# Six layer norms shared between VectorE and ScalarE, products behind the next chunk's transposes, a low-rank part over three bank pairs

## The chip, the cores and the metric

The kernel runs on one core of a Trainium2 chip. A core has TensorE (PE in the profile, with PEld for its weight loads), VectorE (DVE), ScalarE (ACT), GpSimd (POOL) and SyncE (SP), which here only issues DMAs. The metric is the device time of one execution in microseconds, lower is better. All times below are microseconds unless marked ns.

## The reference

A network of two layers with three blocks each, on x of 64 batches x 32 steps x 128 features (2048 tokens in float32). Before every block the tokens are layer normalised, and its result is added to x:

```python
def _layernorm(x, axis=-1, eps=1e-05):
    m = jnp.mean(x, axis=axis, keepdims=True)
    v = jnp.var(x, axis=axis, keepdims=True)
    return (x - m) / jnp.sqrt(v + eps)

x = x + xattn0(ctx, layernorm(x))        # stage A
x = x + scan0(layernorm(x))              # stage B: selective scan, ends in a layer norm of its own
x = x + ffn0(layernorm(x))               # stage C: quantised feed-forward with a depthwise convolution
x = x + xattn1(layernorm(x), ctx, mask)  # stage D: 16 heads
x = x + rwkv(layernorm(x))               # stage E
x = x + moe(layernorm(x))                # stage F: 8 experts, one per token
```

(The blocks' names and arguments are shortened here.) In stage E the low-rank part comes first, and the output is normalised again before it is projected:

```python
delta = shifted - x
xl = jnp.tanh((x + delta * xp_mu) @ xp_W1.T)     # 128 -> 160
x5 = jnp.einsum('blnr,hnr->blnh', xl, W2) + x_bias
```

## The kernel before

The 2048 tokens are 16 tiles of 128, and four chunks of four tiles (NC = 4, CH = 512 tokens). `x_tok` holds x with tokens on partitions; `xnT` holds the normalised and transposed tokens, features on partitions, which the products read. The stages run one after another; each engine has one program written out by hand, in which every instruction keeps its place, and semaphores (`wait_ge`, `then_inc`) order the engines among each other. An engine that waits holds up all that stands behind it in its own program.

**A layer norm** is four functions, one for an engine, called with the norm's number k (0 in A, 1 in B, 2 for the one at B's end, 3 in C, 4 in D, 5 in E, 6 for the one at E's end, 7 in F). `ln_dve` (L203) takes the statistics of the four chunks (L210, L213, L215), and after the last of them normalises all four chunks, 16 instructions at L220, counting up `ln_xn` once a chunk. `ln_pool` (L224) raises the variance to the power -1/2 on GpSimd, one instruction per chunk (L227). `ln_pe` (L230) transposes a chunk when it is normalised, four transposes into bank 6 or 7 (L238). `ln_act` (L241) copies the bank to `xnT` and counts up `ln_T` (L244); transposing chunk c waits for the copy of chunk c - 2. Norm 6 reads its tokens from PSUM banks 0 to 3, and its copy applies a weight and bias (L1598).

**Stage A** (L300 to L457). SyncE first loads x, the weights of A and the context of steps 0 to 3, then mask, constants and the remaining weights (2308 KB), and in its loop (L298) the context of step t + 4 (516 KB) when step t is done with its buffer. A step has scores (L338) that wait for the context, a maximum on VectorE (L436), an exponential on ScalarE, and transposes and products. Ahead of its steps VectorE waits until GpSimd has added the output bias to x (`a_biased`, L423) and for the last context rows (`a_last`).

**Stage B** (L603, `b_pe`). After all transposes there are, per chunk, a product for xs (L608) and one for z (L611); z of chunk c >= 2 reuses bank 4 or 5 and waits for ScalarE's Silu of chunk c - 2:

```python
                if c >= 2:
                    pe.wait_ge(sem("b_z"), c - 1)
```

ScalarE (`b_act`) copies the four transposed chunks, then does xs with its bias (L675) and the Silu (L678) chunk by chunk. Eight more products follow (L615, L619), then VectorE splits the result in three bfloat16 parts (L735), and the scan begins.

**Stage D**. Four query products (L1137) after the transposes; VectorE makes qA of each (L1267), ScalarE qB (L1233), GpSimd the operands of the scores (L1099).

**Stage E**. VectorE waits for all of `xnT`, forms the shifted difference of all 2048 tokens (L1606, L1607) and then per chunk the mix (L1611). TensorE multiplies it with the low-rank weights (L1447, L1448) into banks 0 and 1, and ScalarE takes the tanh of both (L1563, L1564). Each chunk's products wait for the tanh of the chunk before. Mixing (L1458) begins after the last tanh. At the end norm 6 and the output products (L1555) stand ahead of norm 7.

**Stage F**. ScalarE first copies x into the rows that are sent to the experts (L1816), then the transposed chunks; the router's products (L1770) follow all transposes. VectorE forms logits, ScalarE their exponential (L1819), and from it come the rows' places, to which GpSimd sends them.

## Time and profile before

| what | value |
|---|---|
| median of 3 runs | 1038.5 us (1033.53 to 1039.49) |
| the profiled execution | 1042.19 us, its span 1040.3 us |
| PE busy | 766.3 us (74%) |
| DVE busy | 647.4 us (62%) |
| ACT busy | 474.8 us (46%) |
| POOL busy | 405.2 us (39%) |
| mean granted clock of TensorE | 0.871 of full speed |

The span is the time between the first and last instruction in the profile; the time of the execution has about 2 us more around it. The granted clock has two levels, 1.0 (2.4 GHz) and 0.5 (1.2 GHz); a figure between them is a stretch with a change in it. In a timeline, neighbouring instructions of one line are merged (x16), the second column is the time from the start of the first to the end of the last, and the brackets hold the idle time of the engine just before and what ended it. "issue" there means that nothing in the profile explains the wait.

### The profile page before, as it was taken

Reading aid. Unit: us, or ns where it says so; the run is one execution under the profiler, and the core shown is the slowest. Engines: PE = TensorE matmul, PEld = TensorE weight load, DVE = VectorE, ACT = ScalarE, POOL = GpSimd, SP = SyncE. Lnnn points to the kernel's source line nnn. Section 1 sums busy time; section 2 is a strip of 40 time slices with the busy share of each in tenths; the row PEclk is TensorE's granted clock in tenths of the full one; section 3 lists DMA queues with packets and bytes.
Section 4 is the critical chain, followed back from the end, with each engine's and each line's share of the span. In section 5 each row is a group of like instructions: output and inputs, shape, how many; then the busy total and the mean of one; then the engine's idle time right before and its main releaser. Section 6 shows DMA issues by size and latency. Waiting matters only on the chain.

```text
span 1040.3 us, 17371 instructions
## 1 busy us (share of the span) xinstructions
PE 766.3 (74%) x5978; PEld 470.5 (45%) x5987; DVE 647.4 (62%) x1361; ACT 474.8 (46%) x1049; POOL 405.2 (39%) x476
## 2 busy tenths in 40 slices
PE   4986477778476565999999998479998665606885
PEld 2653132236364462555555554313332464505775
DVE  4345999988815676677777776624345898722332
ACT  3656765534256563666766766023325131301111
POOL 3006366661100004888888887100000232154553
PEclk9998699999798776999999999689888757657998
DMA  9624930005388600333333332000003000017872
GB/s 262 245 76 123 235 112 1 0 1 180 120 249 244 193 16 1 87 107 114 107 107 107 107 107 77 1 0 10 11 10 86 28 2 3 1 69 255 271 256 87
DMA packets 64758, 105.76 MB, mean 102 GB/s; under 512 B 7914, under 2 KB 47980, under 8 KB 64448
## 3 DMA queue, kind: packets, MB, share of 16 engines
q1 hardware_dynamic: 59888, 83.79, 27.6%
q0 software_dynamic: 4816, 21.26, 5.9%
q8 instruction: 33, 0.54, 0.2%
q14 instruction: 21, 0.17, 0.1%
HBM read 72.35 MB, written 33.14 MB: 101 GB/s over the span
## 4 chain that ended last, share of the span: by engine, by line
PE 27%; DVE 14%; issue 13%; POOL 13%; DMA 6%; ACT 4%; POOLq 1%; SPq 1%; DVEq 0%; ACTq 0%
PE psum L1438 7%; POOL arena L1107 6%; POOL arena L1099 4%; PE psum L1796 3%; DMA arena<-sorted 3%; PE psum L546 3%; DVE arena L1663 2%; PE psum L1458 2%; DMA keys<-ring 2%; PE psum L550 2%; DVE ln_st L210 2%; PE psum L1806 1%; POOL sorted L1745 1%; DVE arena L1669 1%; PE psum L1499 1%
## 5 line engine op out<-in xcount | busy, mean ns | idle before, releaser
L1239 ACT ACTIVATE arena<-psum,arena 128x257 f32<-128x257 f32 x256 | 119.1, 471 | 69.7 <-DVE arena L1273 69.7
L1107 POOL TENSOR_TENSOR arena<-arena 128x512 f32<-128x512 f32 x128 | 133.1, 1040 | 41.2 <-DVE arena L1280 41.2
L227 POOL TENSOR_TENSOR ln_rstd<-ln_var,neg_half 128x4 f32<-128x4 f32 x32 | 32.5, 1015 | 259.2 <-DVE ln_var L215 259.2
L600 POOL TENSOR_TENSOR arena<-arena 128x1024 f32<-128x1024 f32 x32 | 75.4, 2358 | 55.8 <-DVE arena L769 35.2
L1273 DVE TENSOR_REDUCE arena<-psum 128x2 f32<-128x514 f32 x128 | 87.9, 688 | 13.6 <-PE psum L1148 13.0
L1158 PE MATMUL psum<-constants,arena 128*128 128x128 f32 x512 | 85.0, 289 | 15.5 <-POOL arena L1107 13.3
L1148 PE MATMUL psum<-ring,arena 64*128 64x257 f32 x512 | 91.5, 435 | 4.2 <-POOL arena L1099 2.7
L1425 POOL TENSOR_TENSOR arena<-arena 128x1024 f32<-128x1024 f32 (+3 forms) x16 | 19.3, 1208 | 182.7 <-DVE arena L1669 182.7
L1158 PEld LDWEIGHTS psum<-constants,arena 128*128 128x128 f32 x512 | 54.5, 142 | 64.3 <-POOL arena L1107 45.0
L769 DVE TENSOR_TENSOR_SCAN arena<-arena,psum 128x1024 f32<-128x1024 f32 x32 | 73.2, 2286 | 2.8
L1438 PE MATMUL psum<-ring,weights 128*128 128x512 f32 (+2 forms) x128 | 69.1, 672 | 7.1 <-ACT ring L1578 5.4
L632 PE MATMUL psum<-arena,constants 128*128 128x512 f32 x128 | 60.3, 594 | 4.4 <-POOL arena L600 3.0
L638 PE MATMUL psum<-arena 128*128 128x512 bf16 x123 | 35.2, 408 | 38.4 <-DVE arena L769 20.5
L1825 ACT ACTIVATE arena<-psum 128x512 f32<-128x512 f32 x23 | 13.7, 597 | 104.4 <-PE psum L1796 104.4
L1099 POOL TENSOR_TENSOR arena<-constants,arena 128x128 f32<-128x128 f32 x128 | 56.3, 461 | 3.0 <-ACT arena L1233 3.0
L699 ACT ACTIVATE arena<-arena 128x992 f32<-128x992 f32 x32 | 35.6, 1120 | 41.3 <-DVE arena L769 35.9
L550 PE MATMUL psum<-ring,weights 128*128 128x344 f32 x96 | 37.7, 503 | 20.3 <-ACT ring L570 20.1
L1629 DVE SCALAR_TENSOR_TENSOR ring<-psum,vectors,ring 128x512 f32<-128x512 f32 x20 | 15.0, 750 | 59.1 <-PE psum L1458 57.7
L1148 PEld LDWEIGHTS psum<-ring,arena 64*128 64x128 f32 x512 | 39.3, 187 | 27.4 <-issue 21.5
L1280 DVE RECIPROCAL arena<-arena 128x2 f32<-128x2 f32 x128 | 20.3, 159 | 50.0 <-ACT arena L1239 50.0
L238 PE MATMUL psum<-constants,xn_tok 128*128 128x128 f32 x80 | 20.4, 424 | 41.3 <-DVE xn_tok L220 41.2
L1239 ACT ACTIVATION_READ_ACCUMULATOR arena<-psum,arena 128x1 f32 x256 | 50.2, 196 | 0.0
(289 smaller groups left out, 1722.8 us busy)
## 6 DMA issues: line engine op xcount, KB each, us to landing
ring<-keys SPq DMA_DIRECT2D x64, 386.0 KB, 3.0
arena<-in_ctxT SPq DMA_DIRECT2D x16, 516.0 KB, 4.4
keys<-ring SPq DMA_DIRECT2D x16, 516.0 KB, 9.9
ring<-in_ctxT SPq DMA_DIRECT2D x16, 516.0 KB, 4.1
keys<-ring SPq DMA_DIRECT2D x64, 129.0 KB, 3.8
keys<-ring SPq DMA_DIRECT2D x8, 512.0 KB, 4.9
keys<-v_tok SPq DMA_DIRECT2D x8, 512.0 KB, 4.9
sorted<-blank SPq DMA_DIRECT2D x1, 2967.0 KB, 11.6
```

The costliest lines, as they stand in the source:

```text
L550: pe.matmul(k_bank[i % 2][:, 0:KU], w("xk"), k_ctx[t % 2][:, u * KU:(u + 1) * KU], start=True, stop=True).then_inc(sem("k_p"), 1)
L600: pool.tensor_tensor(b_hc[q % 4], b_c[q % 4], b_h[q % 2], ALU.mult).then_inc(sem("b_hc"), 1)
L632: ins = pe.matmul(b_Y[:, c * CH:(c + 1) * CH], ident, b_hc[q % 4][:, c * CH:(c + 1) * CH], start=(n == 0), stop=(n == NSTATE - 1), skip_gr ...
L699: act.activation(steps(b_a[q % 4])[:, :, 1:S], steps(b_dt[:, hf * HT:(hf + 1) * HT])[:, :, 1:S], ACT.Exp, scale=b_aneg[:, n:n + 1]).then_i ...
L769: dve.tensor_tensor_scan(b_h[q % 2], b_a[q % 4], b_u[q % 2], 0.0, ALU.mult, ALU.add)\
L1099: ins = pool.tensor_tensor(d_qb[j % 2][:, h * P:(h + 1) * P].rearrange("p (h s) -> p h s", s=S), const(sel).rearrange("p (h s) -> p h s", ...
L1107: pool.tensor_tensor(d_p[j % 2][:, cs, 0:KB * P], d_p[j % 2][:, cs, 0:KB * P], d_rs[j % 2][:, cs].unsqueeze(2).broadcast_to([P, 2, KB * P] ...
L1148: ins = pe.matmul(bank[2 * half + i][:, 0:K2], d_qb[j % 2][rows, half * P:(half + 1) * P], d_keys[j % 4][rows, half * K2P:half * K2P + K2] ...
L1158: ins = pe.transpose(bank[4 + half][:, (c * KB + k) * P:(c * KB + k + 1) * P], d_p[j % 2][:, 2 * half + c, k * P:(k + 1) * P], ident)
L1239: ins = act.activation(d_p[j % 2][:, c, 0:K2], bank[c][:, 0:K2], ACT.Exp, bias=d_nmax[j % 2][:, c:c + 1], accum_out=d_sum[j % 2][:, c:c + 1])
L1273: dve.tensor_reduce(d_nmax[j % 2][:, cs], banks(2 * half, 2).rearrange("p (c k) -> p c k", c=2)[:, :, 0:K2], AX.X, ALU.max, negate=True).t ...
L1438: ins = pe.matmul(bank[2 + o[0] % 6][0:m, :], lhsT, rhs, start=True, stop=True)
```

## The change

Norms 0, 1, 4, 5, 6 and 7 are split: ScalarE normalises chunks 0 and 1 (`ln_half`) as scale * x + bias, with scale the reciprocal deviation and bias its product with minus the mean. VectorE adds one small operation per such chunk (minus the mean) and GpSimd one product. VectorE normalises chunks 2 and 3 after a wait for both of ScalarE's. `ln_pe` can take products (`then`) that it issues for chunk c - 1 behind the transposes of chunk c, and for the last chunk at the end; B, D and F hand theirs over. In A, VectorE's two waits ahead of the steps move into steps 2 and 3. In E the difference and mix are formed chunk by chunk, each behind its own copy, and the low-rank products of the chunks go to bank pairs 0/1, 2/3, 4/5, 0/1. In F the copies of x come after the copies of the transposed chunks.

```diff
@@ -202,8 +204,12 @@
+        SPLIT = {0: 2, 1: 2, 4: 2, 5: 2, 6: 2, 7: 2}
+        ln_made = [0]
+
         def ln_dve(dve, k, src, ready, dst=None):
             dst = xn_tok if dst is None else dst
+            first = SPLIT.get(k, 0)
             for c in range(NC):
                 ready(c)
                 for t in range(4 * c, 4 * c + 4):
@@ -212,22 +218,41 @@
                 for t in range(4 * c, 4 * c + 4):
                     ins = dve.bn_aggr(ln_mv[:, t, :], ln_st[:, t, :])
                 link(dve, "dve", ins)
+                if c < first:
+                    dve.tensor_scalar(ln_nm[:, 4 * c:4 * c + 4], ln_mv[:, 4 * c:4 * c + 4, 0], -1.0, None, ALU.mult)
                 dve.tensor_scalar(ln_var[:, 4 * c:4 * c + 4], ln_mv[:, 4 * c:4 * c + 4, 1], EPS, None,
                                   ALU.add).then_inc(sem("ln_var"), 1)
-            for c in range(NC):
+            if first:
+                dve.wait_ge(sem("ln_xn"), NC * k + first)
+            for c in range(first, NC):
                 dve.wait_ge(sem("ln_rstd"), NC * k + c + 1)
                 for t in range(4 * c, 4 * c + 4):
                     ins = dve.tensor_scalar(dst[:, t, :], src[:, t, :], ln_mv[:, t, 0:1],
                                             ln_rstd[:, t:t + 1], ALU.subtract, ALU.mult)
                 ins.then_inc(sem("ln_xn"), 1)
+        def ln_half(act, k, src, dst=None):
+            dst = xn_tok if dst is None else dst
+            for c in range(SPLIT[k]):
+                act.wait_ge(sem("ln_rstd"), NC * k + c + 1)
+                for t in range(4 * c, 4 * c + 4):
+                    ins = act.activation(dst[:, t, :], src[:, t, :], ACT.Identity, scale=ln_rstd[:, t:t + 1],
+                                         bias=ln_nb[:, t:t + 1])
+                ins.then_inc(sem("ln_xn"), 1)
+
         def ln_pool(pool, k):
             for c in range(NC):
+                at = slice(4 * c, 4 * c + 4)
                 pool.wait_ge(sem("ln_var"), NC * k + c + 1)
-                pool.tensor_tensor(ln_rstd[:, 4 * c:4 * c + 4], ln_var[:, 4 * c:4 * c + 4], neg_half[:, :],
-                                   ALU.pow).then_inc(sem("ln_rstd"), 1)
-
-        def ln_pe(pe, k, kt, src=None):
+                ins = pool.tensor_tensor(ln_rstd[:, at], ln_var[:, at], neg_half[:, :], ALU.pow)
+                if c < SPLIT.get(k, 0):
+                    ln_made[0] += 1
+                    ins.then_inc(sem("ln_pow"), 1)
+                    pool.wait_ge(sem("ln_pow"), ln_made[0])
+                    ins = pool.tensor_tensor(ln_nb[:, at], ln_nm[:, at], ln_rstd[:, at], ALU.mult)
+                ins.then_inc(sem("ln_rstd"), 1)
+
+        def ln_pe(pe, k, kt, src=None, then=None):
             src = xn_tok if src is None else src
             for c in range(NC):
@@ -237,6 +262,10 @@
                 for t in range(4):
                     ins = pe.transpose(bank[6 + c % 2][:, t * P:(t + 1) * P], src[:, 4 * c + t, :], ident)
                 ins.then_inc(sem("ln_tr"), 1)
+                if then and c:
+                    then(c - 1)
+            if then:
+                then(NC - 1)
         def ln_act(act, kt):
             for c in range(NC):
@@ -372,6 +401,7 @@
             pipeline(pe, step, NT, A_LAG, 1, 1)
         def a_act(act):
+            ln_half(act, 0, x_tok)
             ln_act(act, 0)
             act.wait_ge(sem("pe_once"), ONCE["a_wqk"])
             act.activation(a_wqk, bank[0][:, 0:P], ACT.Copy).then_inc(sem("a_w"), 1)
@@ -435,6 +465,10 @@
                     dve.wait_ge(sem("a_s"), t + 1)
                     dve.tensor_reduce(a_nmax[j % 2], bank[j % 2][:, 0:K2], AX.X, ALU.max, negate=True)\
                        .then_inc(sem("a_max"), 1)
+                if has(3) and not has(4):
+                    dve.wait_ge(sem("a_biased"), NC)
+                if has(2) and not has(3):
+                    dve.wait_ge(sem("a_last"), 4 * 16)
                 if has(2):
                     dve.wait_ge(sem("a_pv"), t - 1)
                     dve.scalar_tensor_tensor(out=a_cx[j % 2], in0=a_ctxl[:, bass.ds((t - 2) * D, D)],
@@ -450,8 +484,6 @@
                     dve.wait_ge(sem("a_exp"), t)
                     dve.reciprocal(a_rs[(j - 1) % 4], a_sum[(j - 1) % 4]).then_inc(sem("a_rs"), 1)
-            dve.wait_ge(sem("a_biased"), NC)
-            dve.wait_ge(sem("a_last"), 4 * 16)
             pipeline(dve, step, NT, A_LAG, 1, 1)
@@ -601,8 +633,7 @@
             ln_pool(pool, 2)
         def b_pe(pe):
-            ln_pe(pe, 1, 1)
-            for c in range(NC):
+            def inputs(c):
                 pe.wait_ge(sem("ln_T"), NC + c + 1)
                 xc = xnT[:, c * CH:(c + 1) * CH]
                 pe.matmul(bank[c], w("winT", 0, D), xc, start=True, stop=True).then_inc(sem("b_xsp"), 1)
@@ -610,6 +641,8 @@
                     pe.wait_ge(sem("b_z"), c - 1)
                 pe.matmul(bank[4 + c % 2], w("winT", D, 2 * D), xc, start=True, stop=True)\
                   .then_inc(sem("b_zp"), 1)
+
+            ln_pe(pe, 1, 1, then=inputs)
             for c in range(NC):
                 pe.wait_ge(sem("b_xs"), c + 1)
                 pe.matmul(bank[c], w("wdtT"), b_xs[:, c * CH:(c + 1) * CH], start=True, stop=True)\
...
@@ -1131,11 +1165,12 @@
             every_batch(pool, step)
         def d_pe(pe):
-            ln_pe(pe, 4, 2)
-            for c in range(NC):
+            def queries(c):
                 pe.wait_ge(sem("ln_T"), 2 * NC + c + 1)
                 pe.matmul(bank[c], w("xq"), xnT[:, c * CH:(c + 1) * CH], start=True, stop=True)\
                   .then_inc(sem("d_qp"), 1)
+
+            ln_pe(pe, 4, 2, then=queries)
             def scores(b, j, tb, half, first=False):
                 if half == 0:
@@ -1442,10 +1478,10 @@
             pe.wait_ge(sem("ln_T"), 4 * NC)
             for c in range(NC):
                 pe.wait_ge(sem("e_xm"), c + 1)
-                if c >= 1:
-                    pe.wait_ge(sem("e_xl"), c)
-                pe.matmul(bank[0], w("rW1T", 0, P), e_xi[c % 2], start=True, stop=True)
-                pe.matmul(bank[1][0:32, :], w("rW1T", P, 160), e_xi[c % 2], start=True, stop=True)\
+                if c == 3:
+                    pe.wait_ge(sem("e_xl"), 1)
+                pe.matmul(bank[2 * c % 6], w("rW1T", 0, P), e_xi[c % 2], start=True, stop=True)
+                pe.matmul(bank[2 * c % 6 + 1][0:32, :], w("rW1T", P, 160), e_xi[c % 2], start=True, stop=True)\
                   .then_inc(sem("e_xlp"), 1)
             pe.wait_ge(sem("e_xl"), NC)
@@ -1557,11 +1593,12 @@
                 ins.then_inc(sem("e_proj"), 1)
         def e_act(act):
+            ln_half(act, 5, x_tok)
             ln_act(act, 3)
             for c in range(NC):
                 act.wait_ge(sem("e_xlp"), c + 1)
-                act.activation(chunk(e_xlA, c), bank[0], ACT.Tanh)
-                act.activation(chunk(e_xlB, c)[0:32, :], bank[1][0:32, :], ACT.Tanh).then_inc(sem("e_xl"), 1)
+                act.activation(chunk(e_xlA, c), bank[2 * c % 6], ACT.Tanh)
+                act.activation(chunk(e_xlB, c)[0:32, :], bank[2 * c % 6 + 1][0:32, :], ACT.Tanh).then_inc(sem("e_xl"), 1)
             for o, (q, kind, h, e) in enumerate(outs):
                 if e != "act":
                     continue
@@ -1601,11 +1639,11 @@
         def e_dve(dve):
             dve.memset(zeros[:, :], 0.0).then_inc(sem("dve_once"), 1)
             ln_dve(dve, 5, x_tok, lambda c: dve.wait_ge(sem("x_done"), 2 * NC + c + 1))
-            dve.wait_ge(sem("ln_T"), 4 * NC)
-            xs_, ds_ = steps(xnT[:, :]), steps(e_delta)
-            dve.tensor_tensor(ds_[:, :, 1:S], xs_[:, :, 0:S - 1], xs_[:, :, 1:S], ALU.subtract)
-            link(dve, "dve", dve.tensor_scalar(ds_[:, :, 0], xs_[:, :, 0], -1.0, None, ALU.mult))
-            for c in range(NC):
+            for c in range(NC):
+                dve.wait_ge(sem("ln_T"), 3 * NC + c + 1)
+                xs_, ds_ = steps(chunk(xnT, c)), steps(chunk(e_delta, c))
+                dve.tensor_tensor(ds_[:, :, 1:S], xs_[:, :, 0:S - 1], xs_[:, :, 1:S], ALU.subtract)
+                link(dve, "dve", dve.tensor_scalar(ds_[:, :, 0], xs_[:, :, 0], -1.0, None, ALU.mult))
                 if c >= 2:
                     dve.wait_ge(sem("e_xlp"), c - 1)
                 dve.scalar_tensor_tensor(out=e_xi[c % 2], in0=chunk(e_delta, c), scalar=vec("mu"),
@@ -1762,14 +1800,16 @@
                                         oob_is_err=False).then_inc(sem(f"f_out{s % 4}"), 16)
         def f_pe(pe):
-            ln_pe(pe, 7, 5, src=f_tok[:, :, 0:D])
-            for c in range(NC):
+            def logits(c):
                 pe.wait_ge(sem("ln_T"), 5 * NC + c + 1)
                 for t in range(4):
                     tt = 4 * c + t
                     ins = pe.matmul(bank[0][:, tt * NE:(tt + 1) * NE], xnT[:, tt * P:(tt + 1) * P], w("router"),
                                     start=True, stop=True)
-            ins.then_inc(sem("pe_once"), 1)
+                if c == NC - 1:
+                    ins.then_inc(sem("pe_once"), 1)
+
+            ln_pe(pe, 7, 5, src=f_tok[:, :, 0:D], then=logits)
             pe.wait_ge(sem("dve_once"), ONCE["f_ind"])
             ind = f_ind.rearrange("p t e -> p (t e)")
@@ -1810,11 +1850,12 @@
             pipeline(pe, step, NS, F_LAG, 2, 0)
         def f_act(act):
+            ln_half(act, 7, x_tok, dst=f_tok[:, :, 0:D])
+            ln_act(act, 5)
             for c in range(NC):
                 tiles = slice(4 * c, 4 * c + 4)
                 act.wait_ge(sem("x_done"), 3 * NC + c + 1)
                 act.activation(f_tok[:, tiles, D:2 * D], x_tok[:, tiles, :], ACT.Copy).then_inc(sem("f_tok"), 1)
-            ln_act(act, 5)
             act.wait_ge(sem("dve_once"), ONCE["f_rel"])
             act.activation(f_ex, f_lg, ACT.Exp).then_inc(sem("act_once"), 1)
```

The calls of `ln_half` in B, D, E (norms 5 and 6) stand, as in A, just ahead of the stage's copies; the two new tiles are 128 x 16 each.

**TensorE, from stage B's norm to its next eight products.** Names: `xn_tok` is the normalised chunk, `xnT` its transposed copy. Before:

```order
L238 MATMUL psum<-constants,xn_tok 128x128 x16
L608 MATMUL psum<-xnT,weights 128x512
L611 MATMUL psum<-xnT,weights 128x512
L608 MATMUL psum<-xnT,weights 128x512
L611 MATMUL psum<-xnT,weights 128x512
L608 MATMUL psum<-xnT,weights 128x512
L611 MATMUL psum<-xnT,weights 128x512
L608 MATMUL psum<-xnT,weights 128x512
L611 MATMUL psum<-xnT,weights 128x512
L615 MATMUL psum<-arena,weights 128x512
L619 MATMUL psum<-arena,weights 96x512
```

With the change:

```order
L263 MATMUL psum<-constants,xn_tok 128x128 x8
L639 MATMUL psum<-xnT,weights 128x512
L642 MATMUL psum<-xnT,weights 128x512
L263 MATMUL psum<-constants,xn_tok 128x128 x4
L639 MATMUL psum<-xnT,weights 128x512
L642 MATMUL psum<-xnT,weights 128x512
L263 MATMUL psum<-constants,xn_tok 128x128 x4
L639 MATMUL psum<-xnT,weights 128x512
L642 MATMUL psum<-xnT,weights 128x512
L639 MATMUL psum<-xnT,weights 128x512
L642 MATMUL psum<-xnT,weights 128x512
L648 MATMUL psum<-arena,weights 128x512
```

Eight transposes now stand ahead of the first two products, and four of a later chunk ahead of the second pair and of the third.

**VectorE, at the start of stage E.** `ring` holds difference and mix. Before:

```order
L220 TENSOR_SCALAR xn_tok<-x_tok,ln_mv,ln_rstd 128x128 x16
L1606 TENSOR_TENSOR ring<-xnT 128x64x31
L1607 TENSOR_SCALAR ring<-xnT 128x64
L1611 SCALAR_TENSOR_TENSOR ring<-ring,vectors,xnT 128x512 x4
L1629 SCALAR_TENSOR_TENSOR ring<-psum,vectors,ring 128x512
```

With the change:

```order
L230 TENSOR_SCALAR xn_tok<-x_tok,ln_mv,ln_rstd 128x128 x8
L1645 TENSOR_TENSOR ring<-xnT 128x16x31
L1646 TENSOR_SCALAR ring<-xnT 128x16
L1649 SCALAR_TENSOR_TENSOR ring<-ring,vectors,xnT 128x512
L1645 TENSOR_TENSOR ring<-xnT 128x16x31
L1646 TENSOR_SCALAR ring<-xnT 128x16
L1649 SCALAR_TENSOR_TENSOR ring<-ring,vectors,xnT 128x512
L1645 TENSOR_TENSOR ring<-xnT 128x16x31
L1646 TENSOR_SCALAR ring<-xnT 128x16
L1649 SCALAR_TENSOR_TENSOR ring<-ring,vectors,xnT 128x512
L1645 TENSOR_TENSOR ring<-xnT 128x16x31
L1646 TENSOR_SCALAR ring<-xnT 128x16
```

The one difference over 64 batches has become four over 16, each followed by its mix.

**ScalarE, from stage E's last norm to stage F's exponential.** `arena` holds the experts' rows, and `psum` the transposes. Before:

```order
L1598 ACTIVATE xnT<-psum,vectors 128x512 x4
L1816 ACTIVATE arena<-x_tok 128x4x128 x4
L244 ACTIVATE xnT<-psum 128x512 x4
L1819 ACT_TABLE_LOAD
L1819 ACTIVATE arena<-arena 128x128
L1825 ACT_TABLE_LOAD
```

With the change:

```order
L239 ACTIVATE xn_tok<-psum,ln_nb,ln_rstd 128x128 x8
L1636 ACTIVATE xnT<-psum,vectors 128x512 x4
L239 ACTIVATE arena<-x_tok,ln_nb,ln_rstd 128x128 x8
L273 ACTIVATE xnT<-psum 128x512 x4
L1858 ACTIVATE arena<-x_tok 128x4x128 x4
L1860 ACT_TABLE_LOAD
L1860 ACTIVATE arena<-arena 128x128
L1866 ACT_TABLE_LOAD
```

Sixteen normalisations are added, and the copies of x have moved from ahead of the transposed chunks' copies to just ahead of the table load.

## Rows read from the trace of the kernel before

**Rows 1.** Busy time by stage, D and E; columns as named in the first line.

```profile
core 0: us, PE busy (x) PEld busy (x) DVE busy (x) ACT busy (x) POOL busy (x), PEclk, DMA share, GB/s
...
393.50:661.60 268.10, 235.79 (x2152) 134.22 (x2152) 189.03 (x431) 170.34 (x585) 202.94 (x325) 0.95 0.31 89
661.60:894.70 233.10, 174.60 (x1611) 90.03 (x1612) 145.98 (x241) 69.89 (x89) 27.42 (x24) 0.79 0.07 17
```

**Rows 2.** Timeline of stage D's norm: start, length, engine, line, what.

```profile
393.91 0.86 DVE L210 BATCH_NORM_STATS2 ln_st<-x_tok 128x6 f32<-128x128 f32 x4
...
399.47 4.18 DVE L220 TENSOR_SCALAR xn_tok<-x_tok,ln_mv,ln_rstd 128x128 f32<-128x128 f32 x16
...
400.63 4.19 PE L238 MATMUL psum<-constants,xn_tok 128*128 128x128 f32 x16 [8.17 <-DVE xn_tok L220]
...
404.62 4.77 PE L1137 MATMUL psum<-xnT,weights 128*128 128x512 f32 x8
...
408.56 2.49 ACT L1233 ACTIVATE arena<-psum,arena,constants 128x512 f32<-128x512 f32 x3 [0.23 <-DVE arena L1267]
```

**Rows 3.** Groups by source line: duration in ns least/median/most, first and last start.

```profile
L384 ACT ACTIVATE arena<-psum,arena x16: 362/372/373, 17.2 to 64.9; 128x128 f32<-128x128 f32 x16
...
L1598 ACT ACTIVATE xnT<-psum,vectors x4: 777/777/779, 885.6 to 889.4; 128x512 f32<-128x512 f32 x4
...
L1114 POOL TENSOR_TENSOR arena<-arena x64: 190/199/212, 416.7 to 647.4; 128x4 f32<-128x4 f32 x64
```

**Rows 4.** Timeline of stage A, and step 4's load, issued at 22.82 (issues by line).

```profile
21.59 0.76 DVE L436 TENSOR_REDUCE arena<-psum 128x1 f32<-128x257 f32 x2 [5.05 <-POOL x_tok L423]
...
33.67 0.64 PE L338 MATMUL psum<-arena 128*32 128x257 f32 x8 [1.16 <-DMA arena<-in_ctxT]
...
arena<-in_ctxT SPq DMA_DIRECT2D x1, 516.0 KB, 10.7
```

**Rows 5.** Four stretches, columns as in rows 1: the granted clock is PEclk.

```profile
26.00:28.00 2.00, 2.00 (x16) 0.85 (x16) 0.42 (x1) 0.38 (x2) 0.00 (x0) 0.50 1.00 406
82.70:86.10 3.40, 3.40 (x14) 2.54 (x15) 3.14 (x16) 1.50 (x3) 0.00 (x0) 0.50 1.07 300
400.60:406.90 6.30, 6.27 (x19) 4.07 (x20) 3.31 (x13) 2.39 (x4) 3.24 (x2) 0.50 0.00 0
908.70:912.00 3.30, 0.47 (x3) 0.38 (x3) 2.21 (x8) 1.59 (x2) 0.00 (x0) 0.50 0.00 0
```

**Rows 6.** Timeline of stage B behind its norm.

```profile
87.42 0.69 ACT L675 ACTIVATE arena<-psum,vectors 128x512 f32<-128x512 f32 x1 [0.26 <-PE psum L608]
...
88.12 1.28 ACT L678 ACT_TABLE_LOAD   x1
...
89.42 0.69 ACT L678 ACTIVATE arena<-psum,vectors 128x512 f32<-128x512 f32 x1
...
90.65 1.02 PE L611 MATMUL psum<-xnT,weights 128*128 128x512 f32 x2
...
93.22 1.02 PE L615 MATMUL psum<-arena,weights 128*128 128x512 f32 x2
...
101.55 1.22 DVE L735 CAST arena<-arena 96x2048 bf16<-96x2048 f32 x1
```

**Rows 7.** Timeline of stage E's low-rank part.

```profile
673.32 2.23 DVE L1606 TENSOR_TENSOR ring<-xnT 128x1984 f32<-128x1984 f32 x1 [1.84 <-ACT xnT L244]
...
676.61 2.05 PE L1447 MATMUL psum<-ring,weights 128*128 128x512 f32 x2 [3.96 <-DVE ring L1611]
...
681.58 1.10 PE L1447 MATMUL psum<-ring,weights 128*128 128x512 f32 x2 [1.25 <-ACT xn_tok L1564]
...
691.45 1.13 PE L1458 MATMUL psum<-ring,weights 32*128 32x512 f32 x4 [1.16 <-ACT xn_tok L1564]
```

**Rows 8.** Timeline from the output products of E to the exponential of F.

```profile
889.14 4.94 PE L1555 MATMUL psum<-weights,xnT 128*128 128x128 f32 x32
...
905.38 3.79 PE L1770 MATMUL psum<-weights,xnT 128*128 128x8 f32 x32
...
910.18 0.31 ACT L1819 ACTIVATE arena<-arena 128x128 f32<-128x128 f32 x1 [2.69 <-DVE arena L1836]
```

5 lines of the change are left out of this document (added).

## The prediction

> **What bounds the kernel now.** I read, in this order: the busy times by stage, the timeline of one plain layer norm, the timelines of the places where the change acts, and the chain of waits for who released whom. By stage [rows 1] TensorE is busy 235.8 of 268.1 us in stage D and 174.6 of 233.1 in stage E. No engine fills the whole span, so what an edit is worth is read at its own place. The change acts at six layer norms and at one short product loop.
>
> The pattern of a norm [rows 2]: statistics start at 393.91; VectorE begins the 16 normalisations only after all statistics, at 399.47, and needs 4.18. TensorE's transposes run 400.63 to 404.82, one chunk per 1.03, and its products 404.62 to 409.39. The end is the last qB at 411.05, after which GpSimd and then the scores start. ScalarE idles before its first copy.
>
> **Price of one norm.** ScalarE's 128x128 with a bias pointer takes 0.37; a scale pointer beside it adds 0.09 (0.78 for the 128x512 with both against 0.69 with the bias alone) [rows 3, 6]; so 0.46, my estimate from these rows, and about 0.34 from start to start, since neighbouring activations overlap by some 0.1 (16 VectorE ones: 4.18 in all). A chunk of four is then 1.45. GpSimd's added product is 0.20 [rows 3]. VectorE's two added small operations cost 0.09 each. Taken from the start of the statistics, chunk 0 is ready at 4.6 instead of 6.6, chunk 1 at 6.0 instead of 7.7; VectorE waits about 0.3 for them, then does chunks 2 and 3 by 7.1 and 8.2 instead of 8.7 and 9.7. The last normalised chunk is thus 1.6 early in every norm. What follows it decides the rest.
>
> **Stage A: +2.0.** Today VectorE's first maximum waits until 21.59 for GpSimd's bias additions [rows 4]; the change moves that wait to step 3, and with the norm's 1.6 the first maximum can come at about 17.2. But the scores of step 4 end a wait of 1.16 for their load at 33.67 [rows 4]. That load is issued at 22.8, right behind the 2.3 MB of weights, and takes 10.7 [rows 4]; neither it nor the issue ahead of it waits for the steps that become faster. So the 4.4 won at the start end in a longer wait at the same 33.6, and the gain is 0, which is also its upper bound. Steps 0 to 3, at some 3.1 each from about 19 (their own loads), end near 28.3, so TensorE idles about 5 us. In the trace of before, such poor feeding puts the granted clock at 0.50 (first of [rows 5]). After TensorE started again the clock took 3.4 in stage B and 6.3 in stage D to rise [rows 5]. Half of that is lost, since later A steps are bound by TensorE: 1.7 to 3.2. I take 2.0, nearer B, as A's steps feed TensorE densely. Ends: 0 and +3.2.
>
> The Trainium skill, "TensorE: Matmul & The Clock Gate", section "HAM oscillation — how this bites in real kernels", speaks against this edit: a wait for DMA between bursts lets the clock fall back, each time. By that rule the term is about +2.0. By the row alone, whose wait of 1.16 came without a fall, it would be 0, and the sum 2.0 lower. No wait of 5 us for a load is in the trace of before.
>
> **Stage B: +3.0.** Order on TensorE becomes: transposes 0 and 1, products of chunk 0 (xs, z), transposes 2, products 1, transposes 3, products 2 and 3. The clock is at half until 86.1 [rows 5]. Transposes 0 and 1 end at 83.0, products 0 take 2 x 1.7 at half clock and end at 86.3, so transposes 3 end only at 89.4 (86.3 + 0.7 + 1.7 + 0.7) against 86.5 today. ScalarE copies all four transposes before its first bias copy, which today starts at 87.42 [rows 6]; it now starts at 90.0. The table load (1.28) and the first Silu (0.69) follow [rows 6]: z 0 is done at 92.6. The z product of chunk 2 waits for that, as it reuses bank 4; today it starts at 90.65 unhindered [rows 6]. Then P2z, P3xs, P3z run to 95.2, where the next eight products start: today at 93.22 [rows 6]. That is +2.0. The idle 90.2 to 92.6 may take the clock to half again, for up to 1.7 more; I add 1.0. All of it reaches the end, since the last of these eight products leads, through ScalarE's last copy, to VectorE's cast at 101.55 and the whole splitting chain [rows 6]. GpSimd's two additions, which wait for the last copy, slip with it; nobody on this path waits for them. Ends: 0 (clock rises earlier, the z wait vanishes) and +4.5.
>
> **Stage D: -0.8.** Same interleaving, but nobody's bank waits. At half clock until 406.9 [rows 5]: transposes 0, 1 end at 401.1, products 0 at 402.8, transposes 2 403.9, products 1 405.6, transposes 3 406.7, products 2 407.7, products 3 408.55, against 409.39. ScalarE's qB follow from 407.4 on, 0.8 each, and end at 410.3 against 411.05. Ends: -1.6 and +0.5.
>
> **Stage E, first norm and low-rank loop: -9.2.** Today the shifted difference is one operation of 2.23 behind the last copy [rows 7]; per chunk it is a quarter, 0.56, with 0.15 and 0.75 behind it. The last copy comes at about 671.7 instead of 673.3, and TensorE starts at 671.8, not at 676.61. The four chunks today go through one bank pair: products, then ScalarE's tanh pair, then products: from 681.58 to 691.45 three periods of 3.3 pass, each with 1.25 of waiting for ScalarE [rows 7], of which 2.1 are products at full clock. With three pairs the tanh leaves the loop. At half clock chunk 0 takes 3.4 (671.8 to 675.2); the clock then rises during chunk 1, some 5 after the start, so chunk 1 ends at 677.7, chunks 2 and 3 at 1.72 each at 681.1; the tanh pair (1.1) ends at 682.3 against 691.4 for the start of the mixing at 691.45 [rows 7]. Chunk 3 waits for chunk 1's buffer only, free at 677.7. 9.1, and 0.1 for the start. From there TensorE and VectorE alternate as now, so all of it reaches the end. Ends: -11 (clock up at once) and -5 (half clock all through).
>
> **Stage E, last norm: -1.2; stage F: +0.8.** The last norm ends its normalisation 2.0 early, as its reads from PSUM cost VectorE more. The output products, 889.14 to 894.08 [rows 8], can start at 887.3, but at half clock: the same clock edge near 891.3 leaves 1.2. In F the router's products stand between the transposes. Eight such products take 0.95 at full clock [rows 8]; after 908.7, when TensorE had run only them, the clock was 0.50 (last of [rows 5]), so I take the norm at half clock throughout, 1.4 a chunk. Counted from the statistics' start (894.73 now), transposes 3 end at 12.0 instead of 10.8. ScalarE then does copy (0.6), four residual copies (2.2), formerly before the norm, and the table load 1.28, formerly hidden: ready at 16.2 against the exponential's 15.45 (910.18 [rows 8]). That is +0.8. Ends for both together: -3 and +1.5.
>
> For that table load the Trainium skill, "ScalarE: Activation LUTs", section "What ACT_TABLE_LOAD costs", gives 2.66 with its drain. The trace disagrees: loaded at 88.12 for 1.28, the Silu starts at 89.42 [rows 6]. By the page F would cost 1.4 more and the sum would be -4.0.
>
> **Sum.** +2.0 +3.0 -0.8 -9.2 -1.2 +0.8 = -5.4. The profiled execution took 1042.2, 3.7 above the median of 1038.5; on the median the forecast is 1033.1. Its own range is 1029 to 1037.
>
> **Rivals.**
> - *The two losses are absent* (A and B at their lower ends, 0): -10.4, 1028.1. For it: in B the clock could rise one step earlier, and a 1.2 wait in A cost none. Against it: ScalarE's order in B is fixed. Chance 0.20.
> - *The start of A is won too*: the load of step 4 lands 4 earlier, as nothing but the weights ahead holds it; -14.4, 1024. Against: its issue at 22.8 follows the weights' issue, and DMA is busy 1.00 there (first of [rows 5]). Chance 0.05.
> - *Short bursts do not raise the clock*, slower: TensorE is now fed earlier but in pieces. Then in B the products stay at half until about 99 (+3.8 on my term), E's loop runs 4 x 3.43 (+4.3), A goes to 3.2 (+1.2), F +1.0: -5.4 + 10.3 = +4.9, 1043.4. Each us at half costs 0.5, so the change turns slower from 10.8 us more of it than I assume. For: in D 6.3 us of transposes and products at half before it rose. Against: in B it rose after 3.4. Chance 0.13.
> - *The bank pairs do not chain*, since mix and buffers keep chunks 2 and 3 in step with VectorE: E gains 5, sum -1.2, 1037.3. Against: VectorE has under 1.0 per chunk. Chance 0.10.
>
> The forecast keeps 0.52. The range 1026 to 1041 leaves out the second rival, most of the third, and tails. About 1% (10.4 us) is what a measurement of this kernel can tell from no change. Faster by more: half of the first rival, the second, a tail, 0.18; slower by more 0.03; within 0.79.
>
> **What would show it.** A: scores of step 4 still at about 33.6 behind their load, clock 0.50 behind them. B: ScalarE's first bias copy near 14.1 after the statistics' start, not 11.6, and a z product of chunk 2 that waits for the Silu. D: last qB 16.4 behind it. E: start of the mixing about 20.5 after the statistics' start, not 29.7. F: exponential behind its table load. Wrong would be a step 4 that starts early, a B that is no longer, or an E stage whose mixing starts at 25 or later.

## The result and the profile after

The change made the kernel faster, by 12.6 us between the medians: 1023.38 us (median of 4 runs, 1016.72 to 1026.08) against 1036.01 (4 runs beside it, 1029.64 to 1039.49), a ratio of 0.9857 with a 95% interval of [0.9812, 0.9902] (by the ratio the gain is 14.8, and 10.2 to 19.5 by its interval). The forecast was 1033.1 with a range of 1026 to 1041 and a gain of 5.4: the time lies below the range, and the gain was more than twice as large. The profiled execution took 1024.54, its span is 1022.7.

By stage, from windows of the kernel after, columns as in [rows 1]; D and E, and then three stretches in A, D and B in which the forecast said the clock would be low:

```profile
395.50:661.40 265.90, 235.51 (x2152) 133.74 (x2152) 186.96 (x425) 173.16 (x593) 202.93 (x327) 0.96 0.31 90
661.40:883.40 222.00, 172.23 (x1612) 88.03 (x1612) 142.17 (x235) 73.91 (x102) 28.20 (x28) 0.82 0.06 18
...
34.50:38.10 3.60, 3.60 (x31) 2.98 (x35) 0.67 (x3) 2.23 (x7) 0.00 (x0) 0.53 0.18 72
400.10:406.20 6.10, 5.64 (x16) 3.59 (x17) 4.06 (x17) 3.19 (x7) 4.20 (x3) 0.50 0.00 0
92.80:96.00 3.20, 3.20 (x4) 1.44 (x5) 0.00 (x0) 2.30 (x4) 3.20 (x2) 0.51 0.00 0
```

D lost 2.2 us of 268.1, E 11.1 of 233.1. TensorE's busy time in E fell by 2.4 of these 11.1; the other 8.7 is waiting that went.

**A norm**, timeline of D's in the kernel after, to be held against [rows 2]:

```profile
395.48 0.86 DVE L216 BATCH_NORM_STATS2 ln_st<-x_tok 128x6 f32<-128x128 f32 x4
...
398.43 3.19 ACT L239 ACTIVATE xn_tok<-x_tok,ln_nb,ln_rstd 128x128 f32<-128x128 f32 x8 [4.85 <-POOL ln_nb L252]
...
400.13 1.12 PE L263 MATMUL psum<-constants,xn_tok 128*128 128x128 f32 x4 [6.09 <-ACT xn_tok L239]
...
401.65 2.14 DVE L230 TENSOR_SCALAR xn_tok<-x_tok,ln_mv,ln_rstd 128x128 f32<-128x128 f32 x8 [0.38 <-ACT xn_tok L239]
...
407.83 2.94 ACT L1269 ACTIVATE arena<-psum,arena,constants 128x512 f32<-128x512 f32 x4
```

The eight activations take 3.19 (0.40 each from start to start; one alone is 0.48 in its group). The first chunk's transposes start 4.65 after the statistics (before 6.72), and VectorE is done 8.31 after them instead of 9.74: 1.43 early, the forecast's 1.6. The last qB ends at 410.77, 15.29 after the statistics, not 17.14 [rows 2].

**A**: in the timeline of the kernel after, the scores of step 4, against [rows 4]:

```profile
33.27 0.64 PE L367 MATMUL psum<-arena 128*32 128x257 f32 x8 [2.78 <-DMA arena<-in_ctxT]
...
34.43 1.07 PE L378 MATMUL psum<-ring,arena 128*32 128x128 f32 x16
```

They still come at 33.3, behind a wait for the load that has grown from 1.16 to 2.78, and soon after them the clock falls: products that take 0.64 at 28.71 take 1.07 at 34.43.

**B**, against [rows 6]:

```profile
90.00 0.68 ACT L709 ACTIVATE arena<-psum,vectors 128x512 f32<-128x512 f32 x1
...
90.69 1.28 ACT L712 ACT_TABLE_LOAD   x1
91.99 0.69 ACT L712 ACTIVATE arena<-psum,vectors 128x512 f32<-128x512 f32 x1
...
92.73 2.08 PE L642 MATMUL psum<-xnT,weights 128*128 128x512 f32 x2 [2.40 <-ACT arena L712]
...
96.98 1.02 PE L648 MATMUL psum<-arena,weights 128*128 128x512 f32 x2
```

ScalarE's first bias copy is 12.94 behind the statistics (before 11.56), the z product of chunk 2 waits 2.40 for the Silu and runs at half clock (2.08 for two that take 1.02), and the next products start 19.92 behind the statistics, not 17.36.

**E's low-rank part**, against [rows 7]:

```profile
671.04 0.67 DVE L1645 TENSOR_TENSOR ring<-xnT 128x496 f32<-128x496 f32 x1
...
671.52 2.08 PE L1483 MATMUL psum<-ring,weights 128*128 128x512 f32 x2 [0.69 <-ACT xnT L273]
...
675.37 1.52 PE L1483 MATMUL psum<-ring,weights 128*128 128x512 f32 x2
...
677.80 1.13 PE L1483 MATMUL psum<-ring,weights 128*128 128x512 f32 x2
...
679.83 1.12 PE L1483 MATMUL psum<-ring,weights 128*128 128x512 f32 x2
...
683.09 1.13 PE L1494 MATMUL psum<-ring,weights 32*128 32x512 f32 x4 [1.16 <-ACT xn_tok L1601]
```

The products run back to back, 2.03 a chunk at full clock where a period was 3.3, and mixing starts 21.70 behind the statistics; in the kernel before it was 29.66.

**F**, against [rows 8]:

```profile
896.10 2.18 ACT L1858 ACTIVATE arena<-x_tok 128x512 f32<-128x512 f32 x4
898.29 1.28 ACT L1860 ACT_TABLE_LOAD   x1
898.82 0.29 DVE L1875 TENSOR_TENSOR arena<-psum,rows 128x128 f32<-128x128 f32 x1 [7.06 <-PE psum L1807]
...
899.79 0.31 ACT L1860 ACTIVATE arena<-arena 128x128 f32<-128x128 f32 x1 [0.22 <-DVE arena L1877]
```

The exponential comes 16.43 behind the statistics, not 15.45. Note what released it: VectorE, not the table load.

### The profile page after: what moved, and what is told of

It reads as the page before. It is cut to its first block, busy times and chain, and to the rows that moved or that the text cites. A ratio compares the mean times of both kernels' runs of the same rounds, so it can differ in the third digit from the quotient of the medians.

```text
span 1022.7 us, 17417 instructions
## 1 busy us (share of the span) xinstructions
PE 766.9 (75%) x5987; PEld 469.3 (46%) x5987; DVE 636.2 (62%) x1331; ACT 492.6 (48%) x1097; POOL 407.2 (40%) x488
## 4 chain that ended last, share of the span: by engine, by line
PE 29%; POOL 13%; issue 12%; DVE 12%; ACT 5%; DMA 5%; POOLq 1%; SPq 1%; DVEq 0%; ACTq 0%
PE psum L1474 7%; POOL arena L1141 6%; POOL arena L1133 4%; PE psum L1836 3%; DMA arena<-sorted 3%; PE psum L578 3%; DVE arena L1701 3%; PE psum L1494 2%; DMA keys<-ring 2%; PE psum L582 2%; PE psum L1846 1%; POOL sorted L1783 1%; PE psum L1535 1%; DVE arena L1707 1%; PE psum L263 1%
## 5 line engine op out<-in xcount | busy, mean ns | idle before, releaser
L1193 PE MATMUL psum<-constants,arena 128*128 128x128 f32 x512 | 84.9, 289 | 15.4 <-POOL arena L1141 13.3
L1866 ACT ACTIVATE arena<-psum 128x512 f32<-128x512 f32 x23 | 13.7, 597 | 97.3 <-PE psum L1836 97.3
L1836 PE MATMUL psum<-arena,ring 128*128 128x128 f32 x368 | 47.2, 283 | 0.0
## 6 DMA issues: line engine op xcount, KB each, us to landing
sorted<-blank SPq DMA_DIRECT2D x1, 2967.0 KB, 11.3
```

The costliest lines, as they stand in the source:

```text
L1193: ins = pe.transpose(bank[4 + half][:, (c * KB + k) * P:(c * KB + k + 1) * P], d_p[j % 2][:, 2 * half + c, k * P:(k + 1) * P], ident)
L1836: ins = pe.matmul(bank[2 * half + b][:, k * P:(k + 1) * P], ring[:, slot, at:at + P], f_xe[b], start=True, stop=True)
```

## The experiments

**One profiled execution is not enough here.** The first run was the kernel before again, with no edit.

> The kernel before, once more, for how far the lengths of its stages repeat. Counted between the first statistics of the norms the first trace has A 71.5, B 163.1, second to third norm inside B and C 22.9, C 132.1, D 267.9, E 215.6, last norm of E 17.4, F to its exponential 15.5, and from there to the end 130.1. Theory one (the changed kernel's 122.9 in that last part is chance, since no instruction of it was changed): the last part comes out several us off 130.1 here too, the others within 0.5. Theory two (it is part of the gain, by an earlier start): 130.1 again.

1036.17 us, beside 1034.98. Up to the end of D the stages were within 0.8 us of the first profile but D itself, 2.5 longer. Mixing started at 29.82, but the mixing stretch after it (up to VectorE's first operation on `e_ruk`), untouched by the change, took 93.8 us instead of 100.2, and the part from F's exponential on 126.7 instead of 130.1. So the last part does vary, as theory one had it, but so do others, by more than its 0.5. All durations below are therefore means over the profiled executions of kernels that share a stage's code, and the table in the next section gives how many and their spread.

**A without its split norm** (norm 0 on VectorE alone, its two waits ahead of the steps):

```diff
-        SPLIT = {0: 2, 1: 2, 4: 2, 5: 2, 6: 2, 7: 2}
+        SPLIT = {1: 2, 4: 2, 5: 2, 6: 2, 7: 2}
-            ln_half(act, 0, x_tok)
```

> The changed kernel with stage A as before (norm 0 not split, VectorE's two waits ahead of the steps). Theory one (the steps before the load of step 4 only ran into a longer wait, and the clock fell during it): A goes back from 73.0 to 71.5, B starts 1.2 to 1.5 earlier. Rival (A is longer for another reason, such as x or context landing late in that run): A stays near 73. For the part between the norms of B and C and for C: if a late B is partly absorbed by transfers there, these two parts grow by about as much as A shrinks; if not, they stay at 21.9 and 130.9 and the gain of A lasts.

1028.6 us. A took 71.48 (changed 72.97 and 73.70 in two executions, before 71.27 to 72.70), and its step-4 scores came at 33.35 behind a wait of 0.11. The split norm of A, with the two waits moved, gains nothing. B, with the same code, took 190.3 here and 187.5 and 188.6 in those two, so that the shorter A does not show in the whole.

**A's two large loads behind the first tiles' context loads** on SyncE's queue:

```diff
-            sp.dma_start(C[:, P:CN], c_d[:, P:CN]).then_inc(sem("w_load"), 16)
-            sp.dma_start(W[:, 512:WN], w_d[:, 512:WN]).then_inc(sem("w_load"), 16)
                     a_load(sp, j, i + 4 + j)
+            sp.dma_start(C[:, P:CN], c_d[:, P:CN]).then_inc(sem("w_load"), 16)
+            sp.dma_start(W[:, 512:WN], w_d[:, 512:WN]).then_inc(sem("w_load"), 16)
```

> The changed kernel, with the constants and the 2.3 MB of weights for the later stages loaded behind the context loads of stage A instead of ahead of the load of step 4. Theory one (A's start is bound by those transfers): step 4's scores start near 29 instead of 33.6 and A ends 3 to 5 earlier, about 68.5 to 70. Rival (A is bound by its steps, and the load only looks late): A stays at 73. If stage B then waits for the weights, its first product shows it.

1027.41 us. A took 70.48; step 4's scores start at 32.53 with no wait for their load. That is neither the 29 nor the 68.5 to 70 of my theory. Timeline of this run, steps 3, 4 and 5:

```profile
29.66 0.64 PE L369 MATMUL psum<-arena 128*32 128x257 f32 x8
...
32.53 0.64 PE L369 MATMUL psum<-arena 128*32 128x257 f32 x8
...
35.62 0.64 PE L369 MATMUL psum<-arena 128*32 128x257 f32 x8
```

So it was the two large loads ahead of that load that made step 4 wait, as the forecast had it. What held step 4 back from 29 here were the steps before it: the scores of steps 0 and 1 took 1.08 and 1.09 and not 0.64, and step 3's came at 29.66, in the kernel after at 27.55. In four_edits (below), whose steps all ran at full clock, step 4's scores came at 28.87.

**B with its products behind all transposes**, all else as changed:

```diff
-            ln_pe(pe, 1, 1, then=inputs)
+            ln_pe(pe, 1, 1)
+            for c in range(NC):
+                inputs(c)
```

> The changed kernel with stage B's products after all transposes again; the split of its norm stays. Theory one (the copy of the last transposes, behind the interleaved products, holds up ScalarE's first bias copy and so the z products): B goes from 165.6 to about 161.5, that is 1.6 below the kernel before; ScalarE's first bias copy comes 10 after the start of the statistics. Rival (the split norm itself costs what B lost): B stays at 164 or more.

1022.47 us. From the statistics of B, the first bias copy comes at 11.22, the next eight products at 17.03; changed 12.94 and 19.92. My theory had the copy at 10 and too large a gain; its rival fell. From B's first statistics to C's it takes 185.98, where the ten executions with products between the transposes have a mean of 189.1. The products between the transposes cost B some 3 us; the split norm without them gains 0.5 against before's 186.4.

**E's part alone, and all but E's part.** The first is the kernel before with norm 5 split, the differences by chunks and the three bank pairs; the second is the changed kernel without these, with `SPLIT = {0: 2, 1: 2, 4: 2, 6: 2, 7: 2}`. The first's line:

```diff
-        SPLIT = {0: 2, 1: 2, 4: 2, 5: 2, 6: 2, 7: 2}
+        SPLIT = {5: 2}
```

> The kernel before with the change's part in E's first norm alone: split norm 5, differences chunk by chunk, low-rank products in three bank pairs; every other norm, A's start and F as before. Theory 1 (the gain is the change's own, and E's low-rank part is most of it): mixing starts 21.5 to 22 us after E's first statistics as in the changed kernel, against 29.7 to 29.8 before, and the whole is 7.5 to 8.5 us shorter than the kernel before (ratio about 0.992), since nothing after it is reordered. Rival (a shorter burst is paid back by a lower granted clock in the mixing that follows): mixing starts early, but the stretch from there to the first scalar_tensor_tensor of e_ruk takes 97 to 100 us instead of the 93.8 of the second look at before, and the whole gains 4 us or less.

> The changed kernel with E's first norm and low-rank part as before (norm 5 unsplit, one difference over all chunks, one bank pair); all the rest as changed. Theory 1 (steps add up): up to the exponential the rest is worth about A +0.8, B +2.5, C -1, D -2, E's last norm -2, F +1, so -0.7 to -2; ratio 0.998 to 1. Rival (the expert loop and C gain from the change as well, by something that the norms alter): the rest is worth -4 to -6, ratio about 0.995.

Against the same runs of before (median 1037.76), E's part alone took 1025.6, ratio 0.9895 [0.9862, 0.9928], by which it gains 10.9 us; all but it took 1034.87, ratio 0.9986 [0.9950, 1.0023], 1.5 us with an interval that holds 0. E's part carries the gain. Its 10.9 is more than the 8.4 by which mixing starts earlier in it (21.24) than in the first profile of before, though the interval (7.5 to 14.3) holds both.

**What in E's part does it.** One bank pair again, all else as changed (of this diff only the first lines are shown; the second product and both tanh go back to banks 0 and 1 likewise); and one difference over all chunks, all else as changed (the difference's other lines are as before):

```diff
-                if c == 3:
-                    pe.wait_ge(sem("e_xl"), 1)
-                pe.matmul(bank[2 * c % 6], w("rW1T", 0, P), e_xi[c % 2], start=True, stop=True)
+                if c >= 1:
+                    pe.wait_ge(sem("e_xl"), c)
+                pe.matmul(bank[0], w("rW1T", 0, P), e_xi[c % 2], start=True, stop=True)
```

```diff
+            dve.wait_ge(sem("ln_T"), 4 * NC)
+            xs_, ds_ = steps(xnT[:, :]), steps(e_delta)
+            dve.tensor_tensor(ds_[:, :, 1:S], xs_[:, :, 0:S - 1], xs_[:, :, 1:S], ALU.subtract)
             for c in range(NC):
-                dve.wait_ge(sem("ln_T"), 3 * NC + c + 1)
-                xs_, ds_ = steps(chunk(xnT, c)), steps(chunk(e_delta, c))
```

> The changed kernel with E's low-rank products in one bank pair again: chunk c waits for the two hyperbolic tangents of chunk c-1. Theory 1 (the forecast's): the chunk chain is set by VectorE's differences and by the products at half clock, the banks add to it: mixing starts 3 to 6 us later than the 21.7 us after the statistics of the changed kernel. Rival (bank pairs don't matter once the differences come by chunks, since the inputs e_xi have two buffers only and are freed by the products): start within 0.5 us of 21.7.

> The changed kernel with the differences over all four chunks in one instruction, behind the last chunk's copy, as before; bank pairs and split norm stay. Theory 1: the one difference over 2048 columns costs VectorE about 3 us with nothing beside it, so mixing starts 25 to 28 us after the statistics instead of 21.7. Rival (the three bank pairs alone do most of it): 22 to 23.

Mixing starts 25.15 and 24.69 behind the statistics, against 21.2 to 22.1 with both (mean 21.45 of twelve executions). Timeline of the one bank pair, TensorE:

```profile
668.30 2.07 PE L1483 MATMUL psum<-ring,weights 128*128 128x512 f32 x2 [0.69 <-ACT xnT L273]
...
673.47 1.10 PE L1483 MATMUL psum<-ring,weights 128*128 128x512 f32 x2 [1.25 <-ACT xn_tok L1601]
...
676.79 1.10 PE L1483 MATMUL psum<-ring,weights 128*128 128x512 f32 x2 [1.25 <-ACT xn_tok L1601]
```

and of the whole difference, VectorE and TensorE:

```profile
676.05 2.23 DVE L1644 TENSOR_TENSOR ring<-xnT 128x1984 f32<-128x1984 f32 x1 [1.84 <-ACT xnT L273]
...
679.35 2.05 PE L1483 MATMUL psum<-ring,weights 128*128 128x512 f32 x2 [3.97 <-DVE ring L1649]
...
683.17 1.26 PE L1483 MATMUL psum<-ring,weights 128*128 128x512 f32 x2
```

The period of 3.3 and its 1.25 of waiting are back with one pair: against that mean the banks are worth 3.7. The differences by chunks are worth 3.2: they cost VectorE more in all (four of 0.67 for one of 2.23), but start before the last chunk is there. Each is one execution. Of the 8.2 from 29.66 to the mean, 1.3 is left; no run took norm 5's split away alone, so that this is the split's is an inference. Both rivals fell; my theory held for the banks (3 to 6 us) and put the whole difference a little too high (25 to 28, measured 24.7).

With one pair the loop can also miss the clock. In the fourth execution of the kernel before (before4, below) it stayed at half clock throughout, and mixing started 35.28 behind the statistics; the five other executions of the same E had 29.4 to 29.8. Timeline of its last chunk, and a window of the loop:

```profile
691.15 2.04 PE L1447 MATMUL psum<-ring,weights 128*128 128x512 f32 x2 [1.25 <-ACT xn_tok L1564]
...
675.30:695.50 20.20, 15.56 (x16) 2.74 (x16) 2.46 (x4) 3.61 (x7) 0.00 (x0) 0.50 0.00 0
```

In the twelve executions with E's part the clock rose each time, 13.8 to 15.6 behind the statistics. One miss in six beside none in twelve does not show that the change prevents it.

**Is the rest the change's own?** In the executions so far the part from F's exponential on looked shorter in kernels that have E's part. These are unedited repeats of before, after and the two halves.

> The changed kernel once more. Theory 1 (what repeats is the change's, what doesn't is the clock's): B 165.6, norm 3 to norm 4 about 130.9, E's mixing start 21.7, the last norm 15.8 and F to the exponential 16.43, each within 0.5 us; but A, the mixing stretch (98.8 in the first look) and the part from the exponential on (122.9) may differ by 1 to 5 us. Rival (the shorter expert part is the change's own): again 121 to 124.

> The kernel before, third look. Theory 1 (chance of the clock): the mixing stretch takes one of the values 93.8, 97.2 or 100.2 us, and the part from the exponential on lies anywhere between 119 and 130. Rival (E's part makes the expert part shorter): 127 to 130.

> The kernel before, fourth look, on the same chip. Theory 1 (chance of the clock): from the exponential on differs from the third look by up to 5 us, with one fall of the granted clock in the expert part more or less. Rival: 127 to 130 again.

> The changed kernel without E's part, second look. D from its first statistics to E's 264.5 to 266.5 as with every kernel whose D is changed (267.9 to 270.4 where it isn't). From the exponential on: theory 1 (chance) 119 to 130; rival 127 to 130.

> The kernel before with E's part alone, second look. Mixing starts 21.3 us after the statistics; D at 268 to 270; C at 130 to 132. From the exponential on: theory 1 (chance; 118.7 in the first look was luck, as its 1016.1 us lie 9.5 under the median of its runs) 122 to 130; rival 118 to 125.

After again took 1028.31, with E's mixing start at 21.29 and F's 16.43; C was 132.06, where the first gave 130.93. The others took 1035.88, 1040.53, 1036.39 and 1021.9. Windows of six executions: the mixing stretch, and the stretch from the exponential on, in turn before, before4, all_but_e_part2, after, e_part_alone, e_part_alone2; columns as in [rows 1].

```profile
691.40:791.70 100.30, 92.36 (x200) 33.57 (x200) 41.68 (x61) 30.47 (x49) 0.00 (x0) 0.91 0.04 11
910.20:1040.30 130.10, 75.38 (x579) 71.64 (x579) 37.77 (x117) 15.30 (x25) 60.91 (x62) 0.80 0.55 187
```

```profile
696.20:793.30 97.10, 89.24 (x200) 32.26 (x200) 41.69 (x60) 30.43 (x49) 0.00 (x0) 0.95 0.04 11
912.10:1038.70 126.60, 76.09 (x579) 72.48 (x579) 37.66 (x117) 15.30 (x25) 60.95 (x62) 0.78 0.57 193
```

```profile
694.30:794.50 100.20, 92.34 (x200) 33.48 (x200) 41.69 (x60) 30.42 (x49) 0.00 (x0) 0.91 0.04 11
911.30:1034.60 123.30, 74.53 (x579) 70.61 (x579) 37.90 (x117) 15.32 (x25) 60.96 (x62) 0.80 0.58 198
```

```profile
683.10:781.90 98.80, 90.92 (x200) 32.93 (x200) 41.68 (x60) 30.45 (x49) 0.00 (x0) 0.93 0.04 11
899.80:1022.70 122.90, 72.07 (x579) 68.23 (x579) 37.63 (x117) 15.31 (x25) 60.96 (x62) 0.82 0.58 198
```

```profile
683.10:777.00 93.90, 85.94 (x200) 31.46 (x200) 41.55 (x61) 30.50 (x49) 0.00 (x0) 0.98 0.04 11
895.60:1014.30 118.70, 71.87 (x579) 68.25 (x579) 37.74 (x118) 15.32 (x25) 60.95 (x62) 0.82 0.60 205
```

```profile
681.10:778.20 97.10, 89.20 (x200) 32.29 (x200) 41.69 (x61) 30.47 (x49) 0.00 (x0) 0.95 0.04 11
897.40:1020.10 122.70, 71.82 (x579) 67.75 (x579) 37.87 (x117) 15.28 (x25) 60.95 (x62) 0.82 0.58 199
```

The same 200 products take 85.9 to 92.4 by the granted clock (0.98 to 0.91), and the stretch is that much longer or shorter. The last part's rival, that without E's part it stays at 127 to 130, fell: it was 124.7 and 126.6 in before and 123.3 in all_but_e_part2. Six executions without E's part have a mean of 126.8 (123.3 to 130.1), fourteen with it 124.2 (118.7 to 128.0). The difference of 2.6 is about twice what such spreads (2.4 and 2.5) leave uncertain in the means. Sorted by the other parts of the change instead (before four times and E's part alone twice, against the other fourteen) the same executions give 124.9 and 125.0. Whether the 2.6 is chance stays open.

**D's query products behind all transposes, and F's norm whole**, all else as changed:

```diff
-            ln_pe(pe, 4, 2, then=queries)
+            ln_pe(pe, 4, 2)
+            for c in range(NC):
+                queries(c)
```

```diff
-        SPLIT = {0: 2, 1: 2, 4: 2, 5: 2, 6: 2, 7: 2}
+        SPLIT = {0: 2, 1: 2, 4: 2, 5: 2, 6: 2}
```

> The changed kernel with D's query products behind all four transposes, as before. Theory 1 (the gain is the split's, the products between the transposes add to the burst at half clock and hold up the last transposes): the last query copy ends 0 to 1 us earlier than the 14.2 to 15.3 us after the statistics that the changed D shows. Rival (the products between the transposes are what saves the time, as the forecast's -0.8 took it): 16 us or more, as before's 17.1 less the split.

> The changed kernel with F's norm all on VectorE, and the router products still between the transposes; ScalarE's copies and chunk order as before. Theory 1 (the split loses the clock): the burst is as dense as before or denser, the clock comes back behind about 4 us of work and the exponential starts 15.2 to 15.6 us after the statistics. Rival (the products between the transposes lose it): 16.4 or more.

They took 1028.56 and 1021.0. In D the last qB ended 15.40 behind the statistics, with the clock back at 11.0. With products in between it ended at 15.3 in the five executions in which the clock was back at 11.0 to 11.1 (14.2 to 14.6 in the others, where it was back at 8.9 to 9.6). So at the same clock the qB ended 0.1 later without the products in between, where my theory had 0 to 1 earlier; the rival (16 or more) fell, and D's gain is the split's. In F the exponential came at 18.02, not the 15.2 to 15.6 of my theory: without the split, and with products between, the clock does not come back either.

**Copies behind the exponential, late loads, and F as before.** Three kernels, all with B's products behind all transposes. b_plain_copies_late has also the diff below. four_edits has that too, F's router products behind all transposes, and the late loads. edits_f_as_before has the late loads, and F wholly as before (norm whole, products behind, copies of x first).

```diff
             ln_act(act, 5)
-            for c in range(NC):
-                tiles = slice(4 * c, 4 * c + 4)
-                act.wait_ge(sem("x_done"), 3 * NC + c + 1)
-                act.activation(f_tok[:, tiles, D:2 * D], x_tok[:, tiles, :], ACT.Copy).then_inc(sem("f_tok"), 1)
             act.wait_ge(sem("dve_once"), ONCE["f_rel"])
             act.activation(f_ex, f_lg, ACT.Exp).then_inc(sem("act_once"), 1)
+            for c in range(NC):
+                tiles = slice(4 * c, 4 * c + 4)
+                act.wait_ge(sem("x_done"), 3 * NC + c + 1)
+                act.activation(f_tok[:, tiles, D:2 * D], x_tok[:, tiles, :], ACT.Copy).then_inc(sem("f_tok"), 1)
```

> The changed kernel with B's products behind all four transposes, as before, and F's exponential ahead of the four residual copies. Theory 1: B gives back 3.5 us (start of the first bias copy 11.2 after the statistics instead of 12.9), F 0.5 to 1.5 us (the exponential no longer stands behind copies; its table load starts as soon as ScalarE's last chunk copy is done), together 4 to 5 us under the changed kernel, ratio to before about 0.982. Rival: the residual copies, now behind the exponential, hold the write of the sorted rows back and the expert loop starts later by what was won, so only B's 3.5 us are left (0.983 to 0.984).

> As b_plain_copies_late, and also F's router products behind all transposes (not between them), and A's two large weight loads on SyncE's queue behind the first tiles' loads. Theory 1: the router products between transposes cost ScalarE's chunk copies nothing measurable; A is shorter by 1.5 to 2.5 us (70.5 after the first statistics in the one look at the late loads), so 1 to 2 us under b_plain_copies_late. Rival: the late loads move A's saving into B (in the one look B was 166.5 against 165.6), and the two kernels are the same within 0.1%.

> As four_edits, with F's norm not split and its products and copies in the order of before. Theory 1 (the split starts TensorE's transposes two chunks earlier, in a burst during which the clock doesn't come back, so the router products run at half clock: 6.84 us for the 32 in four_edits against 3.79 in the kernel before): from F's first statistics to the exponential 15.4 us instead of 17.1, and the kernel is 1 to 2 us faster than four_edits (1015 to 1016, ratio 0.978 to 0.979). Rival (how the clock comes back there is chance): 16.4 or more again.

b_plain_copies_late: 1023.4, ratio 0.9872 [0.9811, 0.9933]; the exponential again at 16.43, though no copy stood before it, so that of my theory's gain in F (0.5 to 1.5) nothing came; B took 186.0. four_edits: 1016.94, ratio 0.9801 [0.9741, 0.9860], 20.8 us under the same runs of before (1037.76); A took 66.8 and F 17.12. By the medians it lies 6.5 under b_plain_copies_late, where my theory had 1 to 2; the intervals overlap. edits_f_as_before: 1019.6, ratio 0.9807 [0.9761, 0.9852]; A 69.9, F 15.43, so its 1.7 in F did not show in the total; my theory had 1015 to 1016. A's 66.8 and 69.9 are the same code: the scores of steps 0 and 1 took 0.64 each in the first and 1.08 and 1.09 in the second. The three with late loads have a mean of 69.0 for A, against 73.3 with the split norm and early loads: of the edits tried behind the change this one moved its stage the most. four_edits and edits_f_as_before are by their median faster than the changed kernel, whose ratio was 0.9857 [0.9812, 0.9902], but the intervals overlap.

What holds F's exponential is TensorE, with VectorE behind it. Timelines: four_edits (split, products behind), before3 (whole, products behind), edits_f_as_before (whole, products behind):

```profile
880.80 3.30 PE L263 MATMUL psum<-constants,arena 128*128 128x128 f32 x12 [0.42 <-ACT arena L239]
...
883.89 6.84 PE L1811 MATMUL psum<-weights,xnT 128*128 128x8 f32 x32
```

```profile
897.49 4.19 PE L238 MATMUL psum<-constants,arena 128*128 128x128 f32 x16 [7.38 <-DVE arena L220]
...
901.47 6.83 PE L1770 MATMUL psum<-weights,xnT 128*128 128x8 f32 x32
```

```profile
881.91 3.79 PE L263 MATMUL psum<-constants,arena 128*128 128x128 f32 x16 [7.37 <-DVE arena L230]
...
885.54 4.07 PE L1811 MATMUL psum<-weights,xnT 128*128 128x8 f32 x32
```

The 32 router products take 6.84 at half clock and 3.8 to 4.1 where it rose. before3 has the very code of before [rows 8] and did not get the clock: its exponential came at 18.56 instead of 15.45. The clock stayed at half in four_edits, with the split and the products behind, and in f_norm_whole, with neither the split nor the products behind. Each is one execution, and before3 shows a miss by chance, so which of the two loses the clock is not shown.

## Why the prediction was wrong, by its steps

Two steps failed. The forecast let the clock rise in D at its old time, and so gave D -0.8, where it measured -2.4. And it put every stretch that no edit touches at 0 without a width, on one profile as its base: they came to -2.8 in the means, for a cause that stays open, and the base was 2.5 above the median beside which the result was taken (1038.5 against 1036.0).

All durations are means of profiled executions of kernels with the same code in that stage (their number, lowest to highest); the last column is the forecast's term. Of the three rows whose code is the same everywhere, C is sorted by the norms around it, the two others by whether E's part is in the kernel.

| from first statistics to | code as before | as changed | difference | forecast |
|---|---|---|---|---|
| A: of B | 71.9 (7; 71.3 to 72.7) | 73.3 (10; 71.8 to 76.7) | +1.4 | +2.0 |
| B: of C | 186.4 (6; 186.0 to 186.8) | 189.1 (10; 187.3 to 190.6) | +2.7 | +3.0 |
| C: of D, code unchanged | 131.2 (6; 130.0 to 132.2) | 130.7 (14; 129.2 to 132.5) | -0.5 | 0 |
| D: of E | 267.9 (6; 266.4 to 270.4) | 265.4 (13; 264.3 to 266.4) | -2.4 | -0.8 |
| E: end of mixing | 129.2 (6; 123.6 to 132.4) | 118.9 (12; 115.1 to 122.6) | -10.3 | -9.2 |
| E: from there to its last norm, unchanged | 85.9 (6) | 86.1 (14) | +0.3 | 0 |
| last norm of E: of F | 17.1 (6; 16.0 to 17.4) | 15.4 (14; 14.5 to 16.1) | -1.7 | -1.2 |
| F: exponential | 16.0 (6; 15.4 to 18.6) | 16.4 (10; all 16.4) | +0.5 | +0.8 |
| exponential to the end, unchanged | 126.8 (6; 123.3 to 130.1) | 124.2 (14; 118.7 to 128.0) | -2.6 | 0 |

They sum to -12.6, as much as the medians differ, but that is in part luck: the last row is +0.1 when sorted like the rows of the norms (above), and the sum -9.9. The six edited rows alone make -9.8 against the forecast's -5.4. With them as measured the forecast would have been 1028.7, inside its range; it took the base and the untouched stretches as well to leave it. No edited term came out worse than forecast.

The granted clock falls and rises at other places in executions of the same code, and the rows' spreads go by it. The bullets give, from the windows of each execution, how long behind the statistics it was back at full.

- **A, +2.0: near (+1.4), its mechanism in half of the executions.** The wait for step 4's load was 1.06 to 4.01 in ten executions. In five the clock fell behind it, after waits of 2.69 to 4.01, and A took 74.3 in the mean; in the other five, after waits of 1.06 to 2.65, it stayed at full, and A took 72.3, near before's 71.9. The forecast took the fall as certain. In the profiled pair TensorE idled 2.8, not the 5 forecast, since the clock had already fallen at 17.4 and stayed at half to 24.2, so that steps 0 to 3 took longer. Scores of step 4 without such a fall, in d_plain, and the window behind them:

```profile
33.68 0.64 PE L367 MATMUL psum<-arena 128*32 128x257 f32 x8 [2.54 <-DMA arena<-in_ctxT]
...
34.50:38.10 3.60, 3.60 (x51) 2.53 (x53) 1.51 (x5) 2.42 (x8) 0.00 (x0) 1.00 0.43 144
```

- **B, +3.0: held (+2.7)**, with the bias copy, the wait for the Silu (2.40 in all ten) and the half clock behind it as worked out. In five executions, the profiled one among them, the clock was back 8.2 to 9.1 behind the statistics, the copy came at 12.7 to 13.2 and B took 188.0 in the mean. In the other five it was back at 10.1 to 11.3, the copy came at 13.7 to 14.3, around the 14.1 forecast, and B took 190.2. The spread of B among the experiments, a_as_before's 190.3 too, goes by this and not by their edits.
- **D, -0.8: mis-sized, the step that failed.** It measured -2.4. I let the clock rise at the old time, 13.1 behind the statistics. In the kernel after it rose at 11.1, 6.4 behind the first transpose, against 6.3 before, and the transposes start 2.1 earlier. Over all executions it rose 4.3 to 6.3 behind the first transpose with the code before and 4.3 to 6.5 with the code changed, so here the rise moved with the start. Where it came at the same time (11.0 to 11.1) the last qB ended at 16.1 to 16.2 with the code before and at 15.3 with the changed one: the -0.8 of the forecast, and the rest is the clock's.
- **E's low-rank part, -9.2: right in mechanism.** Mixing starts 8.0 earlier in the pair of profiles, and 9.1 earlier in the means, of which 0.9 is before4 alone. The other 1.2 of the table's 10.3 is the mixing stretch, the same code, which differs by the granted clock from 93.8 to 100.5. In the pair mixing comes 1.2 later than forecast: chunk 0 took 3.85 and not 3.4, and chunks 2 and 3 took 2.03 each and not 1.72, though the forecast itself had read 2.1 for a chunk at full clock from [rows 7]. The rival that the bank pairs do not chain fell: they are worth 3.7.
- **E's last norm, -1.2: mis-sized**, -1.7, and not for the reason of D: the transposes start 2.5 earlier, but in nine of fourteen executions the clock was back at 13.0 to 13.9, where five of six with the code before had 13.8 to 14.4, and the norm took 15.6 to 16.1. In the other five it was back at 10.7 to 11.0, and the norm took 14.5 to 14.7. In one of six with the code before it was back at 10.7 too (15.97 instead of 17.1 to 17.4). At like places of the rise the changed code is 1.1 to 1.5 shorter, about as forecast; the rest is how often the early rise came.
- **F, +0.8: the number near (+0.5; +1.0 against the five executions of before that got the clock), its reason wrong.** The forecast put the residual copies and the table load on the path. With the copies behind, the exponential stays at 16.43. Transposes 3 end 12.2 behind the statistics, as forecast (12.0); but the products of chunks 2 and 3 stand behind them at half clock, 3.42, and end at 15.4, and the forecast had not followed them to their end. In the executions of before that got the clock the exponential is at 15.45, in the one that did not at 18.56.
- **The last part, 0 forecast, -2.6 in the means.** Code unchanged, spread 12 us, cause open.
- **The rivals.** Absent losses: fell for B; for A it is what half of the executions show. A's start won too: fell in the changed kernel, and late loads win it (step 4's scores at 28.9 and A 66.8 in the one execution whose early steps ran at full clock). Short bursts don't raise the clock: fell in B, D and E of the changed kernel, and is what its F shows. Bank pairs that don't chain: fell.
- **The base.** I made the sum against one profiled execution whose mixing stretch and last part were both at the slow end (100.2 and 130.1 of ranges 93.8 to 100.5 and 118.7 to 130.1), and gave unchanged stretches no width. The forecast's range of 15 us was worked out from terms alone, where stretches that no edit touches moved single executions by up to 7 and 12 us.

Of the two places that cite the Trainium skill: "TensorE: Matmul & The Clock Gate", section "HAM oscillation — how this bites in real kernels", says that a wait for data between bursts lets the clock fall, at every one of its kernel's waits. The profiled execution of the kernel after agrees, with a fall behind a wait of 2.78, and so do four more; in five others the clock stayed at full behind waits of up to 2.65, so "each time" is not what A shows. "ScalarE: Activation LUTs", section "What ACT_TABLE_LOAD costs", puts 2.66 on a switch of tables, load and drain together. The trace disagrees: after a load of 1.28 that starts at 90.69 the Silu starts at 91.99, 0.02 behind the load's end, so the changed kernel shows no drain either.

## What to carry to other kernels

A loop in which two engines hand a buffer back and forth is worth looking at before any norm: more buffers and smaller pieces, with that norm's split, took 8 us of 1036 here, while sharing out a norm ends its normalisation 1.4 earlier and won only where nothing of fixed time stood behind. Issuing products earlier is no gain when another engine's next step stands behind the work they delay, as B's did. Before a term of 1 or 2 us is believed, look at two or three profiles of the same kernel: what differs between them is the width that the forecast has to have.

## What was not expected of the hardware

- The clock comes back or not in the same code at the same place: 32 router products in 3.79 and in 6.83, 10.8 us of unbroken TensorE work at half clock in before3, and 20.2 us of E's loop at half clock in before4, where the five others got it. All ten executions of F as changed stayed at half clock; of seven with the norm whole and the products behind, one did. With the norm whole but products between (f_norm_whole) it stayed at half, in one execution. What decides is open.
- The mixing stretch has a few lengths (93.8, 97.1, 98.8, and 100.1 to 100.5) and nothing between them in twenty executions.
- A granted clock of 1.00 can mean that there is no record: in weights_late the stretch below reads 1.00, but the scores at 18.37 and 22.65 took 1.08 and 1.09, where they take 0.64 at full clock. The record of the clock in that trace begins only at 26.8. Durations of a known product are the better witness there. Window of that kernel, columns as in [rows 1]:

```profile
17.70:24.00 6.30, 5.61 (x30) 3.14 (x31) 0.62 (x2) 2.28 (x6) 3.56 (x3) 1.00 0.93 254
```
